# A two-layer graph attention block: the source scores of layer 1 spread through a DRAM table instead of TensorE transposes

**Profile.** The page is one execution under the profiler, slowest core; times in us unless marked ns, Lnnn a source line. Parts: engine busy times, 40 slices in busy tenths (PEclk is TensorE's granted clock), DMA queues, the critical chain, the costliest instruction groups (busy, mean ns, idle before and its releaser), DMA issues.

```text
span 369.1 us, 9297 instructions
## 1 busy us (share of the span) xinstructions
PE 355.5 (96%) x2882; PEld 347.7 (94%) x2882; DVE 326.1 (88%) x890; ACT 329.7 (89%) x1221; POOL 325.5 (88%) x623
## 2 busy tenths in 40 slices
PE   7898999999999999999999999999999999999982
PEld 7788999999999999999999999999999999999871
DVE  3986789899999989999998999999898999989895
ACT  2498999999999999999999999999999999999951
POOL 3787999999999999999999999999999999977971
PEclk9899999999999999999999999999999999999996
DMA  7632212333222232332213333222133211111012
GB/s 259 226 115 75 71 30 74 99 102 101 78 87 57 83 101 99 101 102 73 73 67 93 102 99 101 98 75 70 65 99 101 72 59 59 49 40 55 33 59 85
DMA packets 19856, 32.19 MB, mean 87 GB/s; under 512 B 2272, under 2 KB 6880, under 8 KB 19808
## 3 DMA queue, kind: packets, MB, share of 16 engines
q1 hardware_dynamic: 19104, 30.42, 26.0%
q10 hardware_dynamic: 704, 1.18, 0.9%
HBM read 23.20 MB, written 8.39 MB: 86 GB/s over the span
## 4 chain that ended last, share of the span: by engine, by line
PE 86%; DVE 5%; ACT 2%; issue 2%; DMA 2%; POOL 1%; POOLq 0%; DVEq 0%; ACTq 0%
PE ps_xl L584 24%; PE ps_xl L609 23%; PE ps_u L632 14%; PE ps_pT L578 7%; PE ps_z L645 7%; PE ps_l L605 7%; PE ps_l L639 2%; PE ps_z L653 2%; DMA w<-in_W_dram 2%; DVE prod L422 1%; ACT prob L341 1%; ACT lrelu L335 1%; DVE masked L465 1%; DVE resid L504 1%; DVE xl L440 0%
## 5 line engine op out<-in xcount | busy, mean ns | idle before, releaser
L276 POOL TENSOR_TENSOR hT_lo<-hT,hT_hi 128x256 fp32r<-128x256 f32 x128 | 92.7, 744 | 15.6 <-ACT hT_hi L346 15.4
L341 ACT ACTIVATE prob<-lrelu,negmax 128x128 f32<-128x128 f32 x256 | 102.4, 415 | 1.5 <-DVE negmax L481 1.5
L263 POOL TENSOR_SCALAR attn<-prob,rden 128x128 f32<-128x128 f32 x256 | 90.8, 371 | 2.8 <-DVE rden L497 2.8
L335 ACT ACTIVATE lrelu<-ps_z,xl 128x128 f32<-128x128 f32 x256 | 73.2, 374 | 7.5 <-PE ps_z L645 5.9
L632 PE MATMUL ps_u<-attn1T,xl 128*128 128x128 f32 x512 | 67.8, 275 | 0.0
L632 PEld LDWEIGHTS ps_u<-attn1T,xl 128*128 128x128 f32 x512 | 62.2, 192 | 0.3 <-DVE hT L476 0.2
L268 POOL TENSOR_SCALAR masked<-mask,xl 128x128 f32<-128x128 f32 x64 | 50.1, 783 | 8.6 <-DVE xl L437 8.6
L609 PE MATMUL ps_xl<-w_hi,hT_hi 128*128 128x258 f32 x256 | 53.2, 330 | 1.0 <-DVE xl L437 1.0
L341 ACT ACTIVATION_READ_ACCUMULATOR prob<-lrelu,negmax 128x1 f32 x256 | 53.8, 210 | 0.0
L504 DVE SCALAR_TENSOR_TENSOR resid<-ps_l,rden,x_sb 128x256 f32<-128x256 f32 x64 | 31.0, 484 | 24.6 <-PE ps_l L605 24.4
L251 POOL TENSOR_TENSOR xT_lo<-xT_sb,xT_hi 128x256 fp32r<-128x256 f32 x64 | 47.2, 737 | 2.1 <-DVE w_lo L554 1.9
(11 more groups left out here) (67 smaller groups left out, 846.2 us busy)
## 6 DMA issues: line engine op xcount, KB each, us to landing
xT_sb<-in_xT_dram SPq DMA_DIRECT2D x32, 256.0 KB, 2.7
x_sb<-in_x_dram SPq DMA_DIRECT2D x32, 256.0 KB, 2.7
out_dram<-y_sb SPq DMA_DIRECT2D x32, 256.0 KB, 2.2
adj_sb<-in_adj_dram SPq DMA_DIRECT2D x32, 128.0 KB, 2.1
w1T<-in_W1T_dram SPq DMA_DIRECT2D x1, 512.0 KB, 4.0
w<-in_W_dram ACTq DMA_DIRECT2D x1, 512.0 KB, 5.6
w<-in_W_dram SPq DMA_DIRECT2D x1, 512.0 KB, 7.7
att_all<-in_att_b_dram ACTq DMA_DIRECT2D x1, 384.0 KB, 8.7
```

The costliest lines, as they stand in the source:

```text
L263: last = nc.gpsimd.tensor_scalar(attn1[:, g % 3, h], prob1[:, g % 2, h], rden1[:, g % 3, h:h + 1], 1.0, ALU.mult, ALU.mult)
L276: last = nc.gpsimd.tensor_tensor(hT_lo[:, g % 2, heads], hT[:, g % 2, heads], hT_hi[:, g % 2, heads].bitcast(F32), ALU.subtract)
L335: last = nc.scalar.activation(lrelu1[:, g % 3, h], ps_z1[:, h, :], ACT.Prelu, bias=xl[:, g % LR, h // HH, target:target + 1], alpha=NEG_SLOPE)
L341: return nc.scalar.activation(prob1[:, b, h], lrelu1[:, g % 3, h], ACT.Exp, bias=negmax1[:, b, h:h + 1], accum_out=den1[:, b, h:h + 1])
```

**Old kernel.**

| | before |
|---|---|
| median of 3 runs | 371.26 us (371.09 to 372.36) |
| profiled execution | 371.33 us, span of the records 369.1 us |
| granted TensorE clock, share of full | 0.987 |
| TensorE matmul busy | 355.5 us (96%) |
| TensorE weight load busy | 347.7 us (94%) |
| VectorE busy | 326.1 us (88%) |
| ScalarE busy | 329.7 us (89%) |
| GpSimd busy | 325.5 us (88%) |
| DMA | 19856 packets, 32.19 MB |

**Reference program.**

```python
xl = (x @ W).reshape(B, N, H, F)
asrc = jnp.einsum('bnhf,hf->bnh', xl, a_src)
adst = jnp.einsum('bnhf,hf->bnh', xl, a_dst)
e = jax.nn.leaky_relu(asrc[:, :, None, :] + adst[:, None, :, :], NEG_SLOPE)
e = jnp.where(mask[..., None], e, NEG_INF)
attn = jax.nn.softmax(e, axis=1)
out = jnp.einsum('bsdh,bshf->bdhf', attn, xl)
# mask = (adj > 0) | eye;  h = elu(layer 1);  y = layernorm(x + layer 2)
```

**Change tried.** The masked addition of 512 on VectorE and the four transposes of layer 1's logits on TensorE are gone. VectorE now copies the four heads' source scores (128x4) out of PSUM; one DMA writes them to a DRAM table, turned, so that a head lies in one piece; a second DMA, issued after the first has landed, reads the table's 2 KB back onto all 128 partitions. TensorE transposes the mask itself once per graph. VectorE adds the spread source score, the target score (a scalar per partition) and the turned mask, one head at a time, reading the mask from PSUM; ScalarE's leaky ReLU is one 512-wide activation from SBUF. The logits of a graph are made two steps after its scores, and several later stages lie one step later. The order inside each engine's `step` is new, GpSimd's addition for layer 2 is a tensor_tensor with a broadcast operand, and there are eight output buffers instead of four. Of the `step` functions the diff shows VectorE's, then the head of TensorE's.

```diff
-    STORE = 13
+    STORE = 14
-        masked1 = sb("masked1", [P, 2, H, P])
+        score_table = nc.dram_tensor("score_table", (B, H, P), F32, kind="Internal").ap()
+        score = sb("score", [P, 3, H])
+        score_rows = sb("score_rows", [P, 3, H, P])
+        logit1 = sb("logit1", [P, 2, H, P])
-        y_sb = sb("y_sb", [P, 4, D])
+        y_sb = sb("y_sb", [P, RR, D])
-        ps_z1 = psum("ps_z1", [P, H, P])
+        ps_mask = psum("ps_mask", [P, P])
-        FIRST, STEPS = -2, B + STORE
+        FIRST, STEPS = -3, B + STORE
...
+            def spread_scores(g):          
+                sp.wait_ge(scores_done, g + 1)
+                sp.dma_start(score_table[g].rearrange("h n -> n h"), score[:, g % 3], allow_slow_non_contiguous=True).then_inc(table_in, 16)
+                sp.wait_ge(table_in, 16 * (g + 1))
+                sp.dma_start(score_rows[:, g % 3].rearrange("p h n -> p (h n)"),
+                             score_table[g].rearrange("h n -> (h n)").partition_broadcast(P)).then_inc(rows_in[g % 3], 16)
...
-                nc.gpsimd.tensor_scalar(masked2[:, g % 2], mask[:, g % MR], xl2[:, g % 3, DO:DO + 1], 0.0,
-                                        ALU.add, ALU.add).then_inc(masked2_done, 1)
+                nc.gpsimd.tensor_tensor(masked2[:, g % 2], mask[:, g % MR], xl2[:, g % 3, DO:DO + 1].broadcast_to([P, P]),
+                                        ALU.add).then_inc(masked2_done, 1)
...
             def leaky1(g):
-                act.wait_ge(xl_done, g + 1)
-                act.wait_ge(z1_made, g + 1)
-                for h in range(H):
-                    target = HH * F + HH + h % HH
-                    last = nc.scalar.activation(lrelu1[:, g % 3, h], ps_z1[:, h, :], ACT.Prelu,
-                                                bias=xl[:, g % LR, h // HH, target:target + 1], alpha=NEG_SLOPE)
-                last.then_inc(lrelu1_done, 1)
+                act.wait_ge(logit1_done, g + 1)
+                nc.scalar.activation(lrelu1[:, g % 3], logit1[:, g % 2], ACT.Prelu, alpha=NEG_SLOPE).then_inc(lrelu1_done, 1)
...
-            def mask_scores1(g):
-                source = ps_xl[:, :, HH * F:HH * F + HH].unsqueeze(3).broadcast_to([P, HG, HH, P])
-                every_head = mask[:, g % MR].unsqueeze(1).unsqueeze(1).broadcast_to([P, HG, HH, P])
-                dve.wait_ge(mask_done, g + 1)
+            def scores(g):
                 dve.wait_ge(xl_made, g + 1)
-                nc.vector.tensor_tensor(masked1[:, g % 2].rearrange("p (j h) n -> p j h n", j=HG), source, every_head,
-                                        ALU.add).then_inc(masked1_done, 1)
+                nc.vector.tensor_copy(score[:, g % 3].rearrange("p (j h) -> p j h", j=HG),
+                                      ps_xl[:, :, HH * F:HH * F + HH]).then_inc(scores_done, 1)
+
+            def logits1(g):
+                dve.wait_ge(xl_done, g + 1)
+                dve.wait_ge(mask_turned, g + 1)
+                dve.wait_ge(rows_in[g % 3], 16 * (g // 3 + 1))
+                for h in range(H):
+                    target = HH * F + HH + h % HH
+                    last = nc.vector.scalar_tensor_tensor(logit1[:, g % 2, h], score_rows[:, g % 3, h],
+                                                          xl[:, g % LR, h // HH, target:target + 1], ps_mask[:],
+                                                          ALU.add, ALU.add)
+                last.then_inc(logit1_done, 1)
...
-            def logits1(g):
-                after(pe, lrelu1_done, g)
-                pe.wait_ge(masked1_done, g + 1)
-                for h in range(H):
-                    last = nc.tensor.transpose(ps_z1[:, h, :], masked1[:, g % 2, h], ident[:])
-                last.then_inc(z1_made, 1)
+            def mask_transpose(g):
+                after(pe, logit1_done, g)
+                pe.wait_ge(mask_done, g + 1)
+                nc.tensor.transpose(ps_mask[:], mask[:, g % MR], ident[:]).then_inc(mask_turned, 1)
...
             def step(t):
+                if live(t - 3):
+                    max1(t - 3)
+                if live(t - 10):
+                    moments_begin(t - 10)
+                if live(t + 3):
+                    make_mask(t + 3)
+                if live(t - 10):
+                    moments_end(t - 10)
+                if live(t - 12):
+                    layer_norm(t - 12)
                 if live(t - 7):
                     xl2_out(t - 7)
+                if live(t):
+                    scores(t)
+                    xl_out(t)
+                if live(t - 2):
+                    logits1(t - 2)
+                if live(t - 8):
+                    max2(t - 8)
                 if live(t - 9):
                     invert2(t - 9)
                 if live(t - 3):
                     invert1(t - 3)
                 if live(t - 9):
                     residual(t - 9)
+                if (t - 10) % PAIR == PAIR - 1 and live(t - 10):
+                    variances((t - 10) // PAIR)
                 if live(t - 5):
                     elu(t - 5)
...
             def step(t):
                 if live(t - 6):
-                    product2_first(t - 6)
+                    combine1(t - 6)
+                if live(t - 5):
+                    attn1_transpose(t - 5)
+                if live(t - 10):
+                    combine2(t - 10)
+                if live(t - 7):
+                    product2_first(t - 7)
                 if live(t):
                     product1_first(t)
+                if live(t - 7):
+                    product2_rest(t - 7)
+                if live(t):
                     product1_rest(t)
+                if live(t - 2):
+                    mask_transpose(t - 2)
...
```

More of the change, by code:

```diff
@@ L147, in gat_block_program @@
         adj_in = [sem(f"adj_in{k}") for k in range(RING // PAIR)]
-        y_out = [sem(f"y_out{k}") for k in range(2)]
+        table_in = sem("table_in")
+        rows_in = [sem(f"rows_in{k}") for k in range(3)]
+        y_out = [sem(f"y_out{k}") for k in range(RR // PAIR)]
         xl_made = sem("xl_made")
-        z1_made = sem("z1_made")
+        mask_turned = sem("mask_turned")
         pT_made = sem("pT_made")
@@ L169, in gat_block_program @@
         xl_done = sem("xl_done")
-        masked1_done = sem("masked1_done")
+        scores_done = sem("scores_done")
+        logit1_done = sem("logit1_done")
         max1_done = sem("max1_done")
@@ L216, in store @@
             def store(q):
-                slot = q % 2
+                slot = q % (RR // PAIR)
                 sp.wait_ge(y_done, q * PAIR + PAIR)
                 sp.dma_start(out[q], y_sb[:, slot * PAIR:slot * PAIR + PAIR, :]).then_inc(y_out[slot], 16)
+            def spread_scores(g):
[4 more added lines that the diff above has]
+                             score_table[g].rearrange("h n -> (h n)").partition_broadcast(P)).then_inc(rows_in[g % 3], 16)
             def step(t):
+                if live(t):
+                    spread_scores(t)
                 if t % PAIR == 0 and live(t + 3 * PAIR):
@@ L224, in step @@
                     load_adj(t // PAIR + 3)
-                if t % PAIR == 0 and live(t - 4):
-                    load_x((t - 4) // PAIR)
+                if t % PAIR == 0 and live(t - 6):
+                    load_x((t - 6) // PAIR)
                 if (t - STORE) % PAIR == PAIR - 1 and live(t - STORE):
@@ L240, in _ @@
             for s in y_out:
-                sp.wait_ge(s, 16 * (PAIRS // 2))
+                sp.wait_ge(s, 16 * (PAIRS * PAIR // RR))
         @block.gpsimd
@@ L285, in step @@
                     low_x(t + 1)
+                if (t - 11) % PAIR == PAIR - 1 and live(t - 11):
+                    deviations((t - 11) // PAIR)
+                if live(t - 8):
+                    mask_scores2(t - 8)
+                if live(t + 2):
+                    high_x(t + 2)
                 if live(t - 4):
                     normalise(t - 4)
[L288 to L291, removed]
                 if live(t - 6):
                     low_h(t - 6)
-                if 2 <= t < 2 + H:
+                if 1 <= t < 1 + H:
                     pool.wait_ge(w2_hi_ready, 1)
-                    low_w2(slice(t - 2, t - 1), slice(0, DO))
-                if t == 2 + H:
+                    low_w2(slice(t - 1, t), slice(0, DO))
+                if t == 1 + H:
                     pool.wait_ge(w2_hi_ready, 2)
                     low_w2(slice(0, H), slice(DO, W2C))
-                if live(t - 7):
-                    mask_scores2(t - 7)
             nc.gpsimd.memset(ones[:], 1.0).then_inc(consts_ready, 1)
@@ L372, in step @@
             def step(t):
+                if live(t - 5):
+                    attn1T_out(t - 5)
+                if live(t - 6):
+                    high_h(t - 6)
+                if live(t - 3):
+                    exp1_first(t - 3)
+                if live(t - 9):
+                    prob2T_out(t - 9)
+                if live(t - 8):
+                    leaky2(t - 8)
```

(41 more changed lines are left out.)

**Outcome.** Slower: a run takes 125.4% more time than it did.

The changed kernel takes 837.94 us (836.21 to 839.29, 4 runs) against 371.27 us: 2.254 times as long, with an interval of 2.249 to 2.259.

A forecast was written before the change was run, and what follows sets the result against it. VectorE was to replace TensorE as the bound, at 5.30 us a graph against 5.29: 371.3 us before, + 0.6 for 64 graphs, + about 3.5 for the one-step-deeper pipeline's ends, gave 375 us, range 358 to 391.

The forecast's parts named there:

- The table write was put at 4 to 5 us: DRAM write of the scores: more and smaller pieces than a 4 KB load of 3.5 us, so an estimated 4 to 5 us.
- should just fit: Path through DRAM, scores to rows: two steps, 10.6 us, suffice; beyond 5.3 us the write would set the period.
- The write was set against the period alone: Sync queue: the next graph's table write cannot start before the last lands; 4 to 5 us was compared with 5.3 us.
- the 375 us predicted: Whole kernel: 64 x 0.01 = +0.6 us for the graphs and about +3.5 us for the deeper pipeline's ends.
- TensorE would shed 0.30 us a graph and could run at 4.99 us: Masked-score transposes on TensorE: one in four stays, 19.4 us shed in all, from 5.29 us a graph.
- VectorE would become the bound at 5.30 us: VectorE per graph: 4.90 us of work plus 0.52 gives 5.42, taken as 5.30 because waits stretch some records.
- the prediction's own other way: Additions pitch at 0.2 us or less, VectorE's stretched records shrink, TensorE's 4.99 us sets the period: 355 us; faster given 0.34.
- its main line: VectorE becomes the bound at 5.30 us a graph, kernel 375 us; slower given 0.56, same 0.10.
- VectorE's price: Four 128-wide additions at 0.25 us and a 0.10 us copy replace one 0.58 us addition: 1.10 - 0.58 = +0.52 us.
- That shortening: VectorE records stretched by waits may shrink under the new order, so 5.42 us a graph was taken as 5.30.

**Why the prediction was wrong.**

The main cause: the table write's 512 pieces of 4 bytes lie next to each other in 2 KB of DRAM, land only after 10.9 us (median), and stand in a serial loop of the sync queue: write, wait, read back, issue loads or a store, next write. The loop takes 12.31 us a graph, and 64 graphs take 788 us. In two kernels that read the rows from the input instead of the table, the 512 pieces set 64 bytes apart and nothing else changed, the landing fell from 9.6 to 3.6 us and the kernel from 747.95 to 376.98 us.

Point by point (a step is the time from one table write to the next):

- **The table write was put at 4 to 5 us, from a load of 4 KB that took 3.5 us, and "should just fit" into the 5.3 us of a graph.** This is the step that failed: the write landed in 10.9 us. The loop itself had been named as what would set the period if the write were longer, but the write's length was off by more than twice. The load was no measure for it: it read 128 pieces of 32 bytes, and the write puts 512 pieces of 4 bytes next to each other, 16 of them in each 64 bytes.
- **The write was set against the period alone.** What the queue issues itself, the write, the read back, loads and stores, was put at nothing, and it takes 12.31 - 10.15 (the wait) = 2.16 us of each step. So 4 to 5 us would not have fitted either: written as 128 pieces of 16 bytes the table landed in 4.3 us, and a step of the queue took 5.60 us. With the 512 pieces 64 bytes apart it landed in 3.6 us and a step took 5.17 us; here too the queue set the pace, as it hardly ever waited for VectorE's scores (8.1 us in all, 7.6 of them at the start, against 237.2 us without the write). That this kernel's 376.98 us lie at the 375 us predicted is luck: the 375 us came from 5.30 us a graph on VectorE.
- **What costs is not the number of the pieces alone, the round trip or transfers ahead in the queue.** 512 pieces 512 bytes apart took 3.7 us to land; 128 pieces of 16 bytes, packed, with the same round trip, 4.3 us; the first packed write, with no transfer issued just ahead of it, already 8.3 us. The time is lost behind the DMA engines: in a packed write they had moved everything 6.8 us before the semaphore came, with the pieces 64 bytes apart 0.6 us before.
- **It is not waiting alone.** With the packed write left in, the rows read from the input and nobody waiting for the write, the kernel took 458.06 us, 6.39 us a graph, and loads of 256 KB landed in 12 to 14 us instead of 4.4 (as they do without the write). The wait is the larger part all the same: the same kernel with it took 747.95 us.
- **TensorE would shed 0.30 us a graph and could run at 4.99 us, and VectorE would become the bound at 5.30 us.** The first agrees with what was measured, the second is not shown: with the write and its wait left out the kernel took 360.34 us and a graph 5.00 us, with VectorE busy 39.88 and TensorE 40.00 of 40 us. That is nearer to the prediction's own other way, TensorE's 4.99 us and 355 us, than to its main line; which of the two engines binds was not separated.
- **VectorE's price was +0.52 us a graph.** It measured +0.53 (1.04 + 0.07 - 0.58). The 5.30 us taken for a graph were too many: it was 5.00, because the layer norm's scaling, the mask and the variance's addition shrank by 0.45 us a graph in all. That shortening was foreseen as possible and given 0.12 us. What shortened them, the new order or GpSimd's other instruction, was not tried.
- **The sums.** 360.34 us without the write; + 16.6 for a write that lands in 3.6 us, in a loop of 5.17 us a step instead of 4.87; + 371.0 for its pieces lying together; + 90.0 for reading the rows from the table just written instead of from the input, 71.2 of them in the waits for the write (649.6 us against 578.4): 837.94 us.

TensorE's granted clock was 0.77 between 200 and 240 us, a mean over its two levels of 2.4 and 1.2 GHz, where it had been 1.00 in the kernel before. It fell after the waits had begun: in the step of 404.9 to 416.7 us TensorE did nothing from 406.9 to 409.9 us, was granted 0.50 from 409 to 415 us and 1.00 again from 416 us. Its matmuls lengthened, but they waited 253.9 us for the logits at one line alone, and with the pieces 64 bytes apart the granted clock was 0.988: the clock is a consequence here.

What stays open: where behind the DMA engines the pieces that lie together are held up; whether the shared 64 bytes do it or the small stretch of 2 KB, and from which distance on (128 pieces of 16 bytes, four of them in each 64 bytes, landed in 4.3 us); and why reading the fresh table costs 90 us more than reading the input.

**What to carry to other kernels.**

Before a small DMA goes into a serial loop, look at where its pieces land as well as how many there are: a turned write of single elements into a packed table cost 9.6 to 10.9 us, the same elements 64 bytes apart 3.6 us, and 16-byte pieces 4.3 us. Count the whole loop, with whatever else its queue issues: that came to some 2 us a step here. Take the estimate from a transfer in the same direction, with the same size of piece and the same neighbours, and where there is none, let the range be wide: a serial loop passes an error of 6 us on to each of its steps. A wait on a DMA whose engines have long been idle points to what lies behind them, and then more buffers cure it only in part: eight buffers and no wait brought 747.95 us to 458.06, and no write 360.34.

**What the runs showed of the hardware.**

- 512 writes of 4 bytes to DRAM land in 3.6 to 3.7 us when each has 64 or 512 bytes of its own, and in 9.6 to 10.9 us when they fill 2 KB, 16 of them in each 64 bytes. Where nothing is queued behind the write, the DMA engines do not show it: they stop 6.8 us before the landing. Where transfers are queued behind it, the engines show as busy: 77.0% of the time, against 44.7% for the same packets with the pieces 64 bytes apart.
- The Trainium skill's page "DMA: Bandwidth & Descriptors", section "Rules for kernel authors", says that a non-contiguous last dimension is lowered to one descriptor for each element. The packets under 512 bytes agree: 37088 after and 3296 without the write, 528 a graph, which is the 512 pieces and 16 more.
- The Trainium skill's page "DMA: Bandwidth & Descriptors", section "Specifications", gives 512 bytes as the least size for line rate, with a read-modify-write below it. No run here shows that operation, and the size alone does not set the time: pieces of 4 bytes took 3.6 us or 9.6 us by their places.
- The packed writes also delay others: stores of 256 KB issued just ahead of one landed in 9.6 us, and in 3.7 us with the pieces 64 bytes apart and nothing else changed; loads issued just ahead of one landed in 4.4 to 4.5 us in both.
